# A routed two-layer network in tiles: transposes of tiles 2 to 4 behind the second layer, one weight load behind the first additions

## What was changed

TensorE, ScalarE and VectorE get new orders in steps 2 to 5 (VectorE in 1, 3, 4 and 5). In steps 2 and 3 TensorE does the transposes between the two halves of the second layer, in step 4 behind it, and in step 5 the second layer (tile 3) comes first, then the transposes of tile 5, then the first layer of tile 4. A tile's metadata (bias, gate, rows' destinations) are copied in the step of its transposes and not one step later. GpSimd starts the load of expert 2 after the additions of tile 0, where it did it before them.

```diff
@@ gpsimd
-            pool.wait_ge(w_ready, 2)
-            load_expert(2)
...
+                    if isinstance(t, int) and t == 0:
+                        pool.wait_ge(w_ready, 2)
+                        load_expert(2)
@@ scalar
-                if first_before_next(s):
-                    evict()
-                    round_rows()
-                else:
-                    round_rows()
-                    evict()
-                if exists(s, 2):
+                def scale_out():
...
+                if at(s, 2, 3):
+                    evict()
+                    round_rows()
+                    scale_out()
+                elif at(s, 4):
+                    evict()
+                    scale_out()
+                    round_rows()
+                elif at(s, 5):
+                    scale_out()
+                    round_rows()
+                    evict()
+                else:
+                    round_rows()
+                    evict()
+                    if exists(s, 2):
+                        scale_out()
@@ vector, low_rows
+                            if later(s, 1):
+                                e = dve.value_load(table[0:1, T_EXPERT, bass.ds(s, 1)], min_val=0, max_val=E - 1)
+                                tile_meta(s, i, u % UNROLL, e, later(s, UNROLL))
@@ vector, split_hid
-                            t, i, k = s - 1, (u - 1) % 2, (u - 1) % UNROLL
-                            if later(s, 2):
-                                e = dve.value_load(table[0:1, T_EXPERT, bass.ds(t, 1)], min_val=0, max_val=E - 1)
-                                tile_meta(t, i, k, e, later(s, 1 + UNROLL))
+                            t, i = s - 1, (u - 1) % 2
@@ vector, order
-                if first_before_next(s):
-                    split_hid()
-                    low_rows()
-                else:
-                    low_rows()
-                    split_hid()
-                if isinstance(s, int) and s == 1:
-                    dve.wait_ge(w_high, 2)
...
+                if at(s, 1):
+                    low_rows()
+                    split_hid()
+                    dve.wait_ge(w_high, 2)
+                    low_first(slice(2 * WE, 2 * WE + DC * FF), stage[:, 0:DC * FF])
+                    low_first(slice(2 * WE + DC * FF, 3 * WE), stage[:, DC * FF:WE]).then_inc(w_ready, 1)
+                elif at(s, 3):
+                    split_hid()
+                    low_rows()
+                    sum_out()
+                elif at(s, 4):
+                    split_hid()
+                    sum_out()
+                    low_rows()
+                elif at(s, 5):
+                    sum_out()
+                    low_rows()
+                    split_hid()
+                else:
+                    low_rows()
+                    split_hid()
+                    if exists(s, 2):
+                        sum_out()
@@ tensor
-                if first_before_next(s):
-                    first()
-                    turn_rows()
-                else:
-                    turn_rows()
-                    first()
-                if exists(s, 2):
+                def second(between=None):
...
                             last.then_inc(l2_done, 1)
+                            if between is not None and r == 0:
+                                between()
+
+                if at(s, 2, 3):
+                    first()
+                    second(between=turn_rows)
+                elif at(s, 4):
+                    first()
+                    second()
+                    turn_rows()
+                elif at(s, 5):
+                    second()
+                    turn_rows()
+                    first()
+                else:
+                    turn_rows()
+                    first()
+                    if exists(s, 2):
+                        second()
```

More of the change, by code:

```diff
@@ L327, in routed_at, with at @@
             return full[0] + 1 if full else 0
-        def first_before_next(s):
-            return isinstance(s, int) and 2 <= s <= 4
+        def at(s, *steps):
+            return isinstance(s, int) and s in steps
         def later(s, tile):
@@ L1044, in split_hid, with sum_out @@
                                                         ALU.subtract).then_inc(hid_low, 1)
-                if first_before_next(s):
-                    split_hid()
-                    low_rows()
-                else:
-                    low_rows()
-                    split_hid()
-                if isinstance(s, int) and s == 1:
-                    dve.wait_ge(w_high, 2)
-                    low_first(slice(2 * WE, 2 * WE + DC * FF), stage[:, 0:DC * FF])
-                    low_first(slice(2 * WE + DC * FF, 3 * WE), stage[:, DC * FF:WE]).then_inc(w_ready, 1)
-                if exists(s, 2):
+                def sum_out():
                     with if_real(dve, s - 2, sure):
```

## The computation

```python
probs = jax.nn.softmax(h_flat @ router_w, axis=-1)
gates, idx = jax.lax.top_k(probs, TOPK)                      # TOPK = 2 of E = 8
gates = gates / gates.sum(-1, keepdims=True)
combine = jnp.zeros((N, E), h_flat.dtype).at[jnp.arange(N)[:, None], idx].add(gates)
hid = jax.nn.relu(jnp.einsum('nd,edf->nef', h_flat, exp_w1) + exp_b1)   # D = 256, FF = 1024
eout = jnp.einsum('nef,efd->ned', hid, exp_w2) + exp_b2
y = jnp.einsum('ned,ne->nd', eout, combine)
return x + y.reshape(x.shape)
```

## Where the time went without the edit

| | |
|---|---|
| time, median of 3 runs | 564.86 us (564.48 to 565.61) |
| the profiled execution: time, span | 564.91 us, 563.2 us |
| PE busy | 503.6 us (89%) |
| DVE busy | 346.1 us (61%) |
| POOL busy | 296.3 us (53%) |
| ACT busy | 269.7 us (48%) |
| mean granted clock of TensorE | 0.988 |

### Its profile

The page is one execution under the profiler, slowest core; times in us unless marked ns, Lnnn a source line. Parts: engine busy times, 40 slices in busy tenths (PEclk is TensorE's granted clock), DMA queues, the critical chain, the costliest instruction groups (busy, mean ns, idle before and its releaser), DMA issues.

```text
span 563.2 us, 12338 instructions
## 1 busy us (share of the span) xinstructions
PE 503.6 (89%) x3417; PEld 469.4 (83%) x3418; DVE 346.1 (61%) x884; ACT 269.7 (48%) x573; POOL 296.3 (53%) x276
## 2 busy tenths in 40 slices
PE   0485767898699999999999999999999999999993
PEld 0484756798699999989999999999999999999992
DVE  4978788887445375466645565555736563755651
ACT  4788968234333534535344444545353445344431
POOL 3114678788422676387347732775268525743233
PEclk9999999999899999999999999999999999999997
DMA  4896544356832207406431452237222632042213
GB/s 119 259 349 203 184 163 129 105 184 193 253 54 40 41 22 208 57 19 178 84 47 29 148 115 38 38 101 150 50 38 56 178 66 40 22 59 33 27 19 40
DMA packets 41745, 58.25 MB, mean 103 GB/s; under 512 B 5504, under 2 KB 35328, under 8 KB 41568
## 3 DMA queue, kind: packets, MB, share of 16 engines
q0 software_dynamic: 18208, 35.27, 27.5%
q1 hardware_dynamic: 23168, 22.38, 13.4%
q10 hardware_dynamic: 320, 0.04, 0.0%
HBM read 32.40 MB, written 25.28 MB: 102 GB/s over the span
## 4 chain that ended last, share of the span: by engine, by line
PE 56%; POOL 10%; issue 8%; DVE 5%; ACT 5%; DMA 2%; ACTq 1%; DVEq 1%; SPq 0%; POOLq 0%
PE ps L1230 25%; PE ps L1267 19%; PE ps L1269 10%; POOL sent_rows L482 8%; POOL wts L528 3%; PE ps L1212 2%; DVE hid_hi L1041 2%; ACT hid L688 1%; DVE y_raw L1064 1%; DVE y_raw L1067 1%; DMA sent_rows<-rows,slot_u 1%; DMA got<-sent_rows 1%; ACT wts L718 1%; ACT h_t L597 1%; ACT z L585 1%
## 5 line engine op out<-in xcount | busy, mean ns | idle before, releaser
L1230 PE MATMUL ps<-hin_hi,wts 128*128 128x256 f32 x1184 | 220.4, 284 | 3.2 <-issue 1.7
L1267 PE MATMUL ps<-wts,hid_hi 128*128 x592 | 211.8, 398 | 0.5 <-DVE y_raw L1067 0.5
L515 POOL DMA_INDIRECT out_dram<-y,dest x74 | 117.9, 1593 | 164.4 <-ACT y L707 143.9
L1230 PEld LDWEIGHTS ps<-hin_hi,wts 128*128 128x128 f32 x1184 | 185.6, 190 | 4.3 <-issue 3.7
L1230 PE MATMUL ps<-hin_lo,wts 128*128 128x256 f32 x592 | 166.8, 282 | 0.0
L1269 PE MATMUL ps<-wts,hid_lo 128*128 x592 | 166.4, 281 | 0.0
L688 ACT ACTIVATE hid<-ps,b 128x256 f32<-128x256 f32 x296 | 113.5, 489 | 71.3 <-DVE dest L1018 59.8
L1267 PEld LDWEIGHTS ps<-wts,hid_hi 128*128 128x128 f32 x592 | 112.0, 189 | 26.5 <-issue 0.8
L1230 PEld LDWEIGHTS ps<-hin_lo,wts 128*128 128x128 f32 x592 | 112.6, 190 | 0.0
L707 ACT ACTIVATE y<-y_raw,gate 128x256 f32<-128x256 f32 x74 | 37.8, 510 | 155.8 <-DVE y_raw L1067 155.8
L1269 PEld LDWEIGHTS ps<-wts,hid_lo 128*128 128x128 f32 x592 | 112.2, 189 | 0.0
(11 more groups left out here) (181 smaller groups left out, 369.6 us busy)
## 6 DMA issues: line engine op xcount, KB each, us to landing
stage<-in_L_cond_exp_w_dram POOLq DMA_DIRECT2D x14, 1024.0 KB
got<-sent_rows SPq DMA_DIRECT2D x37, 265.0 KB, 3.2
xin<-in_x_dram SPq DMA_DIRECT2D x8, 512.0 KB, 5.6
out_dram<-xr SPq DMA_DIRECT2D x8, 512.0 KB, 3.6
sent_rows<-pad_rows SPq DMA_DIRECT2D x9, 265.0 KB, 4.2
out_dram<-y,dest POOLq DMA_INDIRECT x74, 3.9
hid<-in_L_cond_exp_w_dram POOLq DMA_DIRECT2D x1, 1024.0 KB, 8.3
first_w<-in_L_cond_exp_w_dram POOLq DMA_DIRECT2D x1, 1024.0 KB, 10.4
```

Of the source, the lines that this page charges most:

```text
L515: nc.gpsimd.indirect_dma_start(out=out, out_offset=bass.IndirectOffsetOnAxis(ap=dest[:, i, r:r + 1], axis=0), in_=y[:, i % 2, r, :], in_of ...
L1230: last = nc.tensor.matmul(hid_ps[:, k // 2, (k % 2) * ET:(k % 2 + 1) * ET], wts[:, off:off + P], part[:, i, tokens], start=(c == 0 and w = ...
L1267: nc.tensor.matmul(y_ps[r], hid_hi[:, i, tokens], w_sides[:, bass.ds(slot, 1), :, cols], start=(k == 0), stop=(k == FC - 1), skip_group_ch ...
```

## Forecast, written ahead of the run

TensorE was taken to bound the loop; before tile 6's transposes 8.9 us could be had (6.0 idle, the rest slow clock). With 0.6 us of tile 4's wait left, the gain was 8.4 us: 556.4 us, range 555.4 to 558.4.

## Timing with the edit

Change in run time: +2.1%.

The changed kernel takes 575.86 us (573.72 to 577.07, six runs) against 564.45 us before (six runs): a ratio of 1.0214, 95% interval 1.0178 to 1.025. It is 11 us slower where 8 us less was forecast.

The account below looks back on a forecast made before the run.

Parts of the forecast that it names:

- nothing later in the loop absorbs the gain: Loop after the early stretch: the whole 8.4 us won before it stays in the kernel's time.
- The premise behind the step: Settled loop over tiles: TensorE bounds it, so only the stretch before can give anything, 8.9 us.
- freed sends and the collision of expert 2's load "as even": Before tile 4's transposes: expert 2's later load frees the last sends but falls on tile 4's load; taken as even.
- the prediction had left 0.6: TensorE before tile 4's transposes: 0.6 us of the 4.31 us wait stays, too short to cost the clock.
- The gap of 1.72 us ahead of tile 2's first layer: TensorE starts this layer 1.72 us late, as VectorE subtracts tile 2's low part late; the change frees it.
- 151.2 had been worked out: TensorE reaches tile 4's transposes at 121.95 + 2 x 0.44 + 3 x 5.65 + 2 x 5.70 = 151.2 us.
- The named way to slower: Expert 2's later load holds tile 4's rows until about 159 us, TensorE idles 8 us: 566 us; slower 0.04.

## Afterwards

### Why the prediction was wrong

The forecast was 556.4 us, 8.4 less than before. The kernel took 575.86 us, 11.4 more than the 564.45 us measured beside it.

**The step that failed: "nothing later in the loop absorbs the gain".** The prediction read the early copy of the metadata as a matter of tile 1, where it does help. But the diff puts it into `low_rows` for every tile. From tile 4 on a copy overwrites the destinations of the tile four back, so VectorE first waits until that tile's rows have been added in DRAM. A step later, as before, that had always happened. A step earlier it had not whenever GpSimd was busy with the next expert's weights: sixteen subtractions, from 187.37 to 206.7 us in the first of six such bursts, then a load, and only then the late additions. VectorE stood still six times, 50.2 us in all, and held up the splitting of hidden values and the sums behind it. TensorE then waited 10.4 us in the loop (8.4 for sums, 2.0 for weights), where it had waited 0.8, and ran at a lower clock behind the longest gaps: 0.66 of full speed over 275 to 280 and 500 to 505 us, and its busy time in the loop grew from 380.8 to 385.1 us. Together the loop from tile 6's transposes on took 404.9 us and not 390.8.

That this is the main cause is shown from both sides. With the metadata of tiles 4 and later alone put back a step, the kernel took 561.95 us, 13.9 less, and that part of the loop 390.8 us again. With the early metadata alone put into the kernel before, it took 580.05 us, against 565.31 us beside it. And it is the wait, not the copying: with the copies of bias and gate still early and only that of the destinations, with its wait, a step later, it took 562.93 us. The 2.0 us for weights are a part that this wait does not explain: there TensorE still waited 2.2 us for them, and the loop took 391.9 us.

The premise behind the step, that in the settled loop the chain of waits runs through TensorE's matmuls alone, did not hold in the kernel before either: from 469.11 to 490.28 us its chain runs through ScalarE's rounding and GpSimd's subtractions of the last expert's weights. TensorE already waited 0.3 us for these weights.

The Trainium skill says in "PSUM — Partial Sum Buffer", section "Engine vs sequencer instructions", that the queues of ScalarE, VectorE and GpSimd are strictly first in, first out. The trace agrees: VectorE did nothing from 208.08 to 218.00 us, although by 209.72 six of eight pieces of the tile before's hidden values lay ready, and GpSimd's additions waited behind its subtractions.

**The second step that failed: freed sends and the collision of expert 2's load "as even".** The prediction took the gain from the sends of the last rows, freed by the later load of expert 2's weights, and the cost of that load falling on tile 4's rows to cancel. The last sends did land earlier, and tile 4's load was issued 1.09 us earlier, but beside the 2 MB of weights it took 8.15 us and not 4.36, so it landed at 154.45 us and not at 151.75. TensorE waited 2.99 us, where the prediction had left 0.6, and the clock fell (0.66 on average from 155 to 160 us). By tile 6 3.4 us were won, not 8.4. With the load put back too, beside the late metadata, the wait disappeared and the kernel took 558.31 us against 561.95. In the kernel with early metadata the same move brought tile 6 only 1.1 us earlier: tile 4's load took 5.35 us, but was issued at 148.04 us, as the last send took 5.26 us to land beside the weights and not 3.76. Over all profiled executions, tile 4's load took 8.15 to 8.86 us where the weights' load came behind tile 0's additions, and at most 5.35 us where it came ahead of them; it was issued at 146.27 to 146.51 us in the first kind and at 146.88 to 148.46 in the second. So both effects are real, and the cost is the larger.

The Trainium skill says in "DMA: Bandwidth & Descriptors", section "Issuing engines are not separate DMA queues", that transfers started by different engines end up on the same 16 DMA engines and interleave. The trace agrees: the load from SyncE's queue nearly doubled in time beside GpSimd's, at a DMA share of 1.05.

**What held.** The gap of 1.72 us ahead of tile 2's first layer closed. TensorE reached tile 4's transposes at 154.49 - 2.99 = 151.50 us, where 151.2 had been worked out. With both costs taken out, tile 6's transposes came 8.1 us earlier and the kernel took 558.31 us, 7.0 less than the 565.31 beside it. The named way to slower, tile 4's rows held back by the moved load until about 159 us, was real in kind: they landed at 154.45 us, which took 5 of 8.4 us by tile 6. Alone it did not make the kernel slower: with only the metadata put back, it took 561.95 us.

### What to carry to other kernels

When an instruction moves a step earlier in an engine that works in order, look at what it waits for, in the steady loop and not only at the place the move was meant for: a wait that never showed because it was a step late can become the longest one. Judge it at the moment when the releasing engine is busiest, here GpSimd at a change of expert. A buffer that is reused after n steps gives n steps only to a writer that stays where it was; copy early what is free early, and keep late what waits for a slow reader.

### What the runs showed of the hardware

In the changed kernel a gap of 2.04 us in TensorE's work at 499.31 us, after 224 us with gaps of at most 1.37 us, was followed by a mean granted clock of 0.66 over five us, as were gaps of 2.99 and 4.67 us. A gap of this size did not always cost the clock. At the same place in the loop, a gap of 2.03 us was followed by 0.66 with the weights' load put back, but one of 2.04 us by 1.00 with the early metadata alone put into the kernel before, and one of 2.21 us by 1.00 with only the destinations copied late. Before the change a gap of 1.72 us at 129.88 us was followed by 1.00. So where such a gap is added, the loss can exceed TensorE's idle time: in the loop of the changed kernel it was 14.0 us, 9.7 us of it idle time and 4.3 us longer busy time.

The same 265 KB load of a tile's rows took 8.15 to 8.86 us where 2 MB of weights had been started 3 to 4 us before it, and 4.24 to 5.35 us where they had been started 7 to 8 us before it.
